# Lookups of the next chunk issued during the softmax of this one, in a graph network's one-pass layers

## The edit

The chunks become 16, then 17 of 24, then 16 tiles: 19 as before. The turned selections and lookups of the first chunk come ahead of everything; those of each later chunk are made during the chunk ahead of it: on ScalarE three before the exponentials, two after them and one more behind two choices; on TensorE at five places of the softmax and one after the fourth product. The first two choices of a chunk are made at the end of the chunk before. The first eight products of a chunk now directly follow its softmax. VectorE's work keeps its order; it only takes the length of the chunk before from the list, where it was always 24.

```diff
-CHUNKS = [(t, min(CH, T - t)) for t in range(0, T, CH)]
+ENDING = (T % CH + CH) // 2
+CHUNKS = [(0, ENDING)] + [(t, CH) for t in range(ENDING, T - ENDING, CH)] + [(T - ENDING, ENDING)]
...
+    for g in groups_of(0):
+        turn(g)
+    for g in groups_of(0)[:2]:
+        choose(g)
     for c in range(NC):
-        groups = groups_of(c)
-        for i, g in enumerate(groups):
+        ahead = groups_of(c + 1) if c + 1 < NC else []
+        for g in ahead[:3]:
             turn(g)
-            if i < 2:
-                choose(g)
         act.wait_ge(f.on_shifted, NC * layer + c + 1)
         act.activation(f.first, f.shift, ACT.Exp)
         act.activation(f.grown, f.shift, ACT.Exp)
         act.activation(f.shrunk, f.gap, ACT.Exp).then_inc(f.on_grown, 1)
-        for g in groups[2:]:
+        for g in ahead[3:5]:
+            turn(g)
+        for g in groups_of(c)[2:4]:
+            choose(g)
+        for g in ahead[5:]:
+            turn(g)
+        for g in groups_of(c)[4:]:
+            choose(g)
+        for g in ahead[:2]:
             choose(g)
...
     def look(c, g):
 
-        if c:
-            pe.wait_ge(f.on_scored, NC * layer + c)
...
     f.begun.receive(pe)
+    for g in groups_of(0):
+        look(0, g)
     for c in range(NC):
         old = list(pairs_of(c - 1)) if c else []
-        groups = list(groups_of(c))
-        for i, g in enumerate(groups):
-            for q in old[2 * i:2 * i + 2] if i < 4 else []:
-                produce(q)
-            look(c, g)
-        for q in old[2 * len(groups):8]:
-            produce(q)
+        ahead = list(groups_of(c + 1)) if c + 1 < NC else []
+
+        def look_ahead(begin, end):
+            for g in ahead[begin:end]:
+                look(c + 1, g)
+
         pe.wait_ge(f.on_scored, NC * layer + c + 1)
         pe.transpose(f.x, f.cells.rearrange("p h t -> p (h t)"), m.ident).then_inc(f.on_answered, 1)
         ends_to_rows(f.ends, ENDS, c)
+        look_ahead(0, 1)
         rows_to_cols(f.chained[c % 2], CHAIN, f.cols, c)
+        look_ahead(1, 2)
         for q in old[8:10]:
             produce(q)
...
         rows_to_cols(f.sums_chained[c % 2], SUM_CHAIN, f.sum_cols, c)
+        look_ahead(2, 4)
         pe.wait_ge(f.on_asked, asked(layer, c, TOTALS))
...
         out.then_inc(f.on_answered, 1)
-    for q in pairs_of(NC - 1):
-        produce(q)
+        look_ahead(4, 5)
+        for i, q in enumerate(pairs_of(c)[:8]):
+            produce(q)
+            if i == 3:
+                look_ahead(5, 6)
```

More of the change, by code:

```diff
@@ L1828, in first_nodes @@
     return first
-CHUNKS = [(t, min(CH, T - t)) for t in range(0, T, CH)]
+ENDING = (T % CH + CH) // 2
+CHUNKS = [(0, ENDING)] + [(t, CH) for t in range(ENDING, T - ENDING, CH)] + [(T - ENDING, ENDING)]
+assert ENDING % KF == 0 and ENDING >= 4 * KF and CHUNKS[-2][0] + CH == T - ENDING
 NC, NG, NQ = len(CHUNKS), T // KF, T // 2
@@ L1844, in answered, with chunk_of @@
     return TOTALS_IN * (NC * layer + c) + what
+def chunk_of(g):
+    return sum(g * KF >= t for t, _ in CHUNKS) - 1
 def groups_of(c):
@@ L1864, in fused_pool @@
         if g >= JF:
-            pool.wait_ge(f.on_scored, NC * layer + (g - JF) * KF // CH + 1)
+            pool.wait_ge(f.on_scored, NC * layer + chunk_of(g - JF) + 1)
         for t in range(g * KF, g * KF + KF):
@@ L2075, in chain, with soften @@
         dve.wait_ge(f.on_asked, asked(layer, c, what))
-    def soften(c, old, first):
+    def soften(c, old):
         b = c % 2
@@ L2082, in soften, with weigh_late, add_late @@
         carried = by_head(f.on_row)[:, :, 0]
+        filled = CHUNKS[c - 1][1] if c else CH
         chained, sums_chained = f.chained[b], f.sums_chained[b]
-        before, sum_before = (by_head(x[1 - b][:, RF:2 * RF])[:, :, CH] for x in (f.chained, f.sums_chained))
+        before, sum_before = (by_head(x[1 - b][:, RF:2 * RF])[:, :, filled] for x in (f.chained, f.sums_chained))
         ops = (ALU.add, ALU.max)
+        pairs, groups, first = [], [], {}
         if old:
             pairs, groups = list(pairs_of(c - 1)), list(groups_of(c - 1))
+            begin, count = CHUNKS[c - 1]
+            first = nodes(begin + CH // 2, begin + count)
+        def weigh_late(i):
+            for g in groups[i:i + 1]:
+                weigh(c - 1, g)
+        def add_late(i):
+            for q in pairs[i:i + 1]:
+                add(q, first)
         dve.wait_ge(f.on_answered, answered(layer, c, X_IN))
@@ L2094, in soften @@
         dve.tensor_copy(f.ends, f.second[:, 0:P:P - 1]).then_inc(f.on_asked, 1)
-        if old:
-            add(pairs[6], first)
+        add_late(6)
         dve.wait_ge(f.on_answered, answered(layer, c, ROWS_IN))
@@ L2102, in soften @@
         step.mark(dve.tensor_scalar(f.gap, f.gap, 0.0, None, ALU.min))
-        if old:
-            weigh(c - 1, groups[4])
-            add(pairs[7], first)
+        weigh_late(4)
+        add_late(7)
         dve.wait_ge(f.on_answered, answered(layer, c, COLS_IN))
@@ L2110, in soften @@
         dve.tensor_tensor(f.shift, f.x, f.most, ALU.subtract).then_inc(f.on_shifted, 1)
-        if old:
-            weigh(c - 1, groups[5])
-            add(pairs[8], first)
+        weigh_late(5)
+        add_late(8)
         dve.wait_ge(f.on_grown, NC * layer + c + 1)
@@ L2119, in soften @@
         step.mark(dve.tensor_tensor(f.brought, sum_before, f.shrunk, ALU.mult))
-        if old:
-            add(pairs[9], first)
+        add_late(9)
         dve.wait_ge(f.on_answered, answered(layer, c, SUM_ROWS_IN))
@@ L2132, in soften @@
                                     f.one_over.unsqueeze(2).to_broadcast(wide), ALU.mult))
-        if old:
-            add(pairs[10], first)
+        add_late(10)
         dve.wait_ge(f.on_answered, answered(layer, c, SUM_COLS_IN))
@@ L2138, in soften @@
         dve.scalar_tensor_tensor(f.total, leads1, f.sum_cols[:, 0:1], f.second, ALU.mult, ALU.add).then_inc(f.on_asked, 1)
-        if old:
-            add(pairs[11], first)
+        add_late(11)
         t, n = CHUNKS[c]
-        first = nodes(t, t + min(n, CH // 2))
+        new = nodes(t, t + min(n, CH // 2))
         dve.wait_ge(f.on_answered, answered(layer, c, TOTALS_IN))
@@ L2147, in soften @@
         step(dve.tensor_tensor(f.attention[:, b].rearrange("p h t -> p (h t)"), f.grown_back, f.inverse, ALU.mult))
-        return first
+        return new
     step.mark(dve.memset(f.flags, 0.0))
@@ L2157, in fused_vector @@
     step(dve.memset(m.acc, 0.0))
-    late = {}
     for c, (t, n) in enumerate(CHUNKS):
         score(c)
-        first = soften(c, c > 0, late)
+        first = soften(c, c > 0)
         half = min(n, CH // 2)
@@ L2175, in fused_vector @@
                     add(q, first)
[L2176 to L2179, removed]
+    late = nodes(t + half, t + n)
+    for q in pairs[6:]:
+        add(q, late)
     dve.wait_ge(f.on_added, T * (layer + 1))
```

## The computation

```python
h = (x @ W).reshape(num_nodes, H, F)
al_s = jnp.einsum('nhf,hf->nh', h, a_s)
al_d = jnp.einsum('nhf,hf->nh', h, a_d)
e = jax.nn.leaky_relu(al_s[src] + al_d[dst], 0.2)
emax = jax.ops.segment_max(e, dst, num_segments=num_nodes)
ee = jnp.exp(e - emax[dst])
denom = jax.ops.segment_sum(ee, dst, num_segments=num_nodes)
alpha = ee / (denom[dst] + 1e-16)
out = jax.ops.segment_sum(alpha[:, :, None] * h[src], dst, num_segments=num_nodes)
```

## Where the time went without the edit

| | |
|---|---|
| time, median of 3 runs | 5734.77 us (5727.97 to 5735.21) |
| the profiled execution, its own time | 5728.3 us |
| its span | 5726.5 us |
| busy PE / DVE / ACT / POOL | 3584.5 / 3586.6 / 2317.2 / 2980.2 us |
| granted TensorE clock, mean | 0.715 of full speed |
| weighing a group, DVE L2054, mean of one | 1213 ns (x280) |
| adding a tile's product, DVE L2066, mean of one | 421 ns (x1320) |
| a gather, POOL L1867, mean of one | 945 ns (x1120) |

### Its profile

How to read it: one execution, slowest core, us unless ns; L and a number is a source line. 1 busy time by engine, 2 the same in 40 slices (tenths; PEclk the granted TensorE clock), 3 DMA queues, 4 the chain that set the end, 5 groups by cost and what they waited for, 6 DMA issues and landing times.

```text
span 5726.5 us, 82206 instructions
## 1 busy us (share of the span) xinstructions
PE 3584.5 (63%) x20638; PEld 3245.8 (57%) x20638; DVE 3586.6 (63%) x8199; ACT 2317.2 (40%) x5545; POOL 2980.2 (52%) x3142
## 2 busy tenths in 40 slices
PE   5898834666155658605676626567675767657676
PEld 3788833555145556505666525566664666646665
DVE  3865525777875553255777665577765777657776
ACT  3011103444043325424555413455544555445554
POOL 0277765777547760006666100666616666267662
PEclk9555557888577779856777758677776777767777
DMA  3233328787123330025555210655526555265552
GB/s 103 73 97 87 86 27 198 225 227 214 51 66 105 105 95 14 6 56 144 135 129 128 62 25 9 149 135 130 129 45 150 136 129 128 49 146 140 127 130 69
DMA packets 716753, 609.76 MB, mean 106 GB/s; under 512 B 471000, under 2 KB 611659, under 8 KB 715568
## 3 DMA queue, kind: packets, MB, share of 16 engines
q0 software_dynamic: 140800, 357.94, 23.5%
q1 hardware_dynamic: 575649, 248.42, 19.0%
HBM read 563.62 MB, written 42.34 MB: 106 GB/s over the span
## 4 chain that ended last, share of the span: by engine, by line
PE 27%; POOL 22%; DVE 16%; issue 14%; ACT 14%; DMA 3%; SPq 1%; DVEq 1%; ACTq 0%; POOLq 0%; PEldq 0%
POOL sb_rows L522 12%; PE bank_low L1974 10%; POOL sorted_edges L487 8%; ACT sb_sel L1914 7%; PE bank_high L1958 6%; ACT sb_sel L1917 3%; PE bank_low L1258 3%; DVE sb_sums L2066 3%; PE bank_high L1974 2%; POOL sb_rows L1867 2%; PE bank_high L1529 2%; DVE sb_sums L885 1%; PE bank_low L1540 1%; PE bank_high L1258 1%; ACT sb_sums L1925 1%
## 5 line engine op out<-in xcount | busy, mean ns | idle before, releaser
L1867 POOL DMA_INDIRECT sb_rows<-row_table,sb_src_i x1120 | 1058.6, 945 | 1559.2 <-DMA dst_table<-sb_w 1104.4
L1867 POOL DMA_INDIRECT sb_h<-row_table,sb_src_i x640 | 605.2, 946 | 277.4 <-issue 182.2
L1974 PE MATMUL bank_low<-sb_sel,sb_rows 128*128 128x128 f32 x3360 | 613.1, 353 | 200.0 <-ACT sb_sel L1917 149.4
L2066 DVE TENSOR_TENSOR sb_sums<-sb_sums,bank_low 128x256 f32 x1320 | 555.2, 421 | 231.2 <-PE bank_low L1974 122.8
L1974 PEld LDWEIGHTS bank_low<-sb_sel,sb_rows 128*128 128x128 f32 x3360 | 566.3, 260 | 205.2 <-ACT sb_sel L1917 151.7
L1958 PE MATMUL bank_high<-sb_sums 128*128 128x4 f32 x3520 | 464.1, 261 | 250.8 <-DMA sb_sums<-dst_table 225.9
L1958 PEld LDWEIGHTS bank_high<-sb_sums 128*128 128x128 f32 x3520 | 474.6, 213 | 253.7 <-issue 242.9
L522 POOL DMA_INDIRECT sb_rows<-v_table,sb_src_i x440 | 436.9, 993 | 239.6 <-issue 132.5
L1914 ACT ACTIVATE sb_sel<-sb_w 128x128 f32<-128x128 f32 x1760 | 555.1, 386 | 0.0
L522 POOL DMA_INDIRECT sb_rows<-k_table,sb_src_i x440 | 416.0, 945 | 193.8 <-issue 129.2
L487 POOL DMA_INDIRECT sorted_edges<-sb_sums x440 | 447.2, 1016 | 126.5 <-issue 117.3
(11 more groups left out here) (397 smaller groups left out, 7536.7 us busy)
## 6 DMA issues: line engine op xcount, KB each, us to landing
sb_sums<-q_table SPq DMA_DIRECT2D x440, 128.0 KB
sb_sums<-loc_rows SPq DMA_DIRECT2D x440, 128.0 KB
sb_rows<-in_dst_row SPq DMA_DIRECT2D x55, 512.0 KB, 3.8
sb_sums<-dst_table SPq DMA_DIRECT2D x1760, 2.0 KB
sb_edge<-run_flags SPq DMA_DIRECT2D x288, 84.0 KB
sb_rows<-row_table,sb_src_i POOLq DMA_INDIRECT x1120
sb_rows<-in_efT SPq DMA_DIRECT2D x55, 260.0 KB
row_table<-sb_h SPq DMA_DIRECT2D x4, 2843.8 KB
```

What stands on the lines that cost most here:

```text
L1867: pool.indirect_dma_start(out=ring_rows(m, t, 1)[:, 0, :], out_offset=None, in_=m.row_table[:, :], in_offset=bass.IndirectOffsetOnAxis(ap= ...
L1974: last = pe.matmul(f.products[q % 4][:, (2 * i + half) * P:(2 * i + half + 1) * P], row[:, half * P:(half + 1) * P], m.sel[:, t % RING, :] ...
L2066: dve.tensor_tensor(w, w, bank, ALU.add).then_inc(f.on_added, 1)
```

## On the chip

Change in run time: -5.0%.

The changed kernel takes 5445.66 us (median of 4 runs, 5444.69 to 5447.66) against 5733.44 us (4 runs) before, a ratio of 0.950 with a 95% interval of 0.9484 to 0.9517. The profiled execution has a span of 5444.4 us.

What follows compares the result with a forecast made beforehand. VectorE's work (about 30 us a chunk) and GpSimd's gather issue (30.0 us) were taken as the bounds; 65 us saved in each of four layers, 260 of 5735 us, gave 5475 us, between 5420 and 5570.

Steps and rivals of the forecast that it cites:

- The wait was on the path: Ahead of each score VectorE waits 4.0 us for lookups, fully exposed; making them one chunk earlier removes it.
- Half of the 1.5 us of waits for products given back: VectorE's waits for products ahead of its additions, 1.5 us an interval: perhaps half of the time comes back.
- 1 us a chunk lost to lookups: In the softmax a lookup of 1.38 us sits between some requests and answers; cost taken as 1 us a chunk.
- An interval of 30.4 us: Score to score, 33.8 us falls to 30.4; VectorE alone needs about 30 us, GpSimd's 24 gathers 30.0 us.
- The ends: A layer's first score waits for 16 gathers, not 24, 10 us earlier; 8 more tiles behind its last cost 6 us.
- The sum: Per layer 61 us saved over 18 intervals, 10 us earlier start, 6 us longer end: 65 us, for four layers 260.
- The way to the other side: In the softmax six lookups each delay an awaited answer: 7.2 us a chunk against 5.5 removed, near 5840 us; slower 0.04.

## Looking back

### Why the prediction was right

The main cause of the measured 5% is that VectorE no longer waits for the lookups ahead of each chunk's score. Before, that wait was 4.0 us in nearly every one of the 72 intervals between scores of the four layers; after, it is nil, and an interval went from 33.9 us to 30.1. With the order of ScalarE and TensorE changed and the chunks left as before, the kernel took 5457.11 us (ratio 0.9526); with the chunks of 16 tiles at both ends alone, 5714.26 us (0.9977), the wait for lookups still in it.

- The wait was on the path, and the change takes it out: right. In sixteen intervals of the last layer VectorE's listed waits fell from 112.6 us (64.1 of them for lookups) to 55.1 us, 3.6 us an interval.
- Half of the 1.5 us of waits for products given back, some 0.75 us: a little too much, 1.5 us became 1.0.
- 1 us a chunk lost to lookups that stand between a request of the softmax and its answer: too much. VectorE's waits for answers inside the softmax rose from 15.8 to 25.4 us in sixteen intervals, 0.6 us each, and 3.9 us of that is one single wait in the layer's second chunk. From score to first weighing a chunk took 5179.70 - 5162.01 = 17.7 us before and 5129.47 - 5111.68 = 17.8 us after, in one chunk of each trace. There the gaps held the lookups.
- An interval of 30.4 us, with VectorE's need of about 30 us and GpSimd's 30.0 us as limits side by side: measured 30.1 to 30.2. Both limits are there, GpSimd's at 30.1 us (24 gathers, one every 1.253 us without a stop) and VectorE's at 29.8. That VectorE's came out so near the forecast 30 is in part two errors that cancel, 0.2 us less given back by the products and 0.4 us less lost in the softmax. With every eighth gather left out in three layers, GpSimd waits for VectorE and the intervals are 29.8 us (5429.88 us in all); with two of six weighings left out on VectorE, GpSimd issues without a stop and they are 30.0 us (5433.34 us).
- The ends: the first score 10 us earlier (measured 32.1 to 21.9 us after the first gather, 10.2), 6 us more behind the last score (from 26.5 to 32.5 us up to the last addition, 6.0).
- The sum: 65 us a layer forecast. In the last layer, from the first gather to the last addition, it was 666.6 - 597.1 = 69.5 us; the 4 us between are 18 intervals at 0.24 us less than the 30.4 taken. From first to last score, where 61 us a layer were forecast, the other three layers gained 67 to 69 us, the last 65: 269 in place of 244, which is most of the 29 us by which 5445.66 us lies under the forecast of 5475, inside its range. The term that was mis-sized is the 0.4 us that the 30.4 puts on top of the two limits of about 30; the gathers without a stop show that hardly 0.1 was needed. (The other three layers also took 609.6 to 610.2 us from first to last score before, where the sum has the last layer's 608.1.)
- The way to the other side, each lookup holding up an answer that VectorE stands waiting for, happened at full size only in the first two chunks of each layer, where two lookups ran 3.58 us at a granted clock of 0.50 and VectorE waited 3.9 us for the answer behind them; but it is near. With the same lookups a chunk ahead but five of them in one block behind the softmax, the kernel took 5712.71 us: they ran 8.70 us while the first product waited behind them, and VectorE waited 5.2 us an interval for products, where the kernel before has 1.5 for products and 4.0 for lookups. And with ScalarE's new order but TensorE's old one it took 6295.10 us, 9% more than before: ScalarE stood 15 us for a lookup to free the buffer of its next turned selection, with the choices that the products need queued behind it. The Trainium skill, "Perfetto Trace Analysis", section "Tensor Engine Instruction (MATMUL, LD_WEIGHTS)", says that ScalarE starts its instructions strictly in queue order; the trace agrees, as those 15.0 us show.

### What to carry to other kernels

An engine in order that does two kinds of work for the same customer can be late with either: put the kind that only needs to be ready by the next round into the gaps in which that engine waits for answers, and not as a block ahead of the work that is wanted now, which only moves the wait. When producer and consumer each have a fixed queue and share few buffers, move both orders together; one alone can cost more than the whole change gains, as ScalarE's did here. Before you forecast the gain of a removed wait, look how far the next limit is: here the gather issue (24 x 1.253 us) and VectorE's chain (29.8 us) lie 0.3 us apart, so neither is worth much by itself now.

### What the runs showed of the hardware

With five lookups of the next chunk in one block behind the softmax, the block cost more than its place in the queue. The windows view of this kernel (us, busy us of each engine with counts, granted TensorE clock, DMA share, GB/s):

```profile
5391.70:5400.30 8.60, 8.60 (x41) 8.59 (x42) 4.96 (x7) 6.19 (x14) 6.48 (x7) 0.50 0.60 139
...
5405.00:5410.00 5.00, 5.00 (x47) 4.99 (x45) 4.01 (x9) 4.91 (x13) 0.96 (x2) 1.00 0.62 125
5376.00:5391.00 15.00, 8.89 (x48) 7.87 (x48) 12.89 (x38) 2.23 (x6) 11.08 (x12) 0.74 0.55 123
```

In the softmax ahead of the block TensorE was busy for 8.89 of 15 us. The block itself then ran with a granted clock of 0.50, the 1.2 GHz level, and its 40 records took 8.70 us, 1.74 us for each lookup of 8; at a full clock of 1.00, 2.4 GHz, one took 0.95 us later in the same chunk. By these rows five would take 4.75 us at the full clock; an estimate from that is that some 4 us of VectorE's wait of 5.35 us in this chunk are the clock and 1.4 us the place in the queue. No run took the two apart. The changed kernel pays this too, for the first three products behind its softmax: 24 records in 5.46 us at 0.50, and the same number in 2.92 us at 0.97 a little later. At the last step of the softmax, shortly ahead of the block, TensorE had stood still for 2.3 us. The Trainium skill, "TensorE: Matmul & The Clock Gate", section "HAM oscillation — how this bites in real kernels", says that a wait between two bursts can drop the clock to half, so that the next burst starts slow; these rows agree, with the clock at 0.50 for the whole block.
